# Gate and up weights of seven experts copied to bf16 in DRAM during attention

### What does this kernel compute?

```python
mod = (silu(c) @ wmod).reshape(B, 6, 1, -1)
sa, ca, ga, sb, cb, gb = (mod[:, i] for i in range(6))   # ga, gb: kept at 0.25 or more in size
h = layernorm(x) * (1 + ca) + sa
x = x + ga * attention(h, W_Q, W_K, W_V, W_O)
h = layernorm(x) * (1 + cb) + sb
ew, ei = top_k(h @ gate_w.T, 2);  ew = softmax(ew)
expert_out[e] = (silu(h @ w_gate[e].T) * (h @ w_up[e].T)) @ w_down[e].T
routed = sum over the two chosen experts of ew * expert_out
shared = (silu(h @ sh_gate.T) * (h @ sh_up.T)) @ sh_down.T
x = x + gb * (routed + sigmoid(h @ se_gate_w.T) * shared)
```

### What was edited?

A new DRAM tensor holds gate and up of experts 1 to 7 in bf16. 112 DMAs on GpSimd's queue, each from a 128 x 2048 f32 tile in DRAM to a bf16 tile in DRAM, are issued in heads 0 to 13: seven in each head beside transposes of the plan, and those that are left (14) at the end of head 13. Afterwards the ring `rD` loads these tiles from the copy; the first load of each expert waits for its copies. Gate and up of expert 0, all down weights and the shared expert are loaded as before.

```diff
-    def want(self, srcs):
-        self.pending.extend(srcs)
+    def want(self, srcs, waits=()):
+        self.pending.extend((x, dict(waits).get(i, ())) for i, x in enumerate(srcs))
         self._load()
...
-            self.ready.append(self.P.dma("gpsimd", self.bufs[i][:, :], self.pending.pop(0), self.sems[i], self.free[i]))
+            src, waits = self.pending.pop(0)
+            self.ready.append(self.P.dma("gpsimd", self.bufs[i][:, :], src, self.sems[i], self.free[i] + list(waits)))
...
+    d_wb = nc.dram_tensor("wbf", [NE - 1, 2 * HC, 128, DC * 128], BF16)
...
+    casts = [(e, hc, w) for e in range(1, NE) for hc in range(HC) for w in range(2)]
+    s_cast = [DSem(P, f"s_cast{e}") for e in range(1, NE)]
+    cast_t = {}
+
+    def cast_some(n):
+        for _ in range(min(n, len(casts))):
+            e, hc, w = casts.pop(0)
+            cast_t[e] = P.dma(G, d_wb[e - 1, 2 * hc + w, :, :], (d_wg, d_wu)[w][e, hc, :, :], s_cast[e - 1])
...
             fill.pull(total * GAP[it[0]] / GAPS)
+            if h < 14 and it[0] == "T" and it[1:] != (0, 0):
+                cast_some(1 if it[1] < 3 or it[2] % 2 == 0 else 0)
         if h < NH - 1:
             fill.drain()
+        if h == 13:
+            cast_some(len(casts))
...
             for hc in range(HC):
-                usrc += [d_wg[i, hc, :, :], d_wu[i, hc, :, :]]
+                if i == 0:
+                    usrc += [d_wg[i, hc, :, :], d_wu[i, hc, :, :]]
+                else:
+                    uwait[len(usrc) - 4] = uwait[len(usrc) - 3] = [cast_t[i]]
+                    usrc += [d_wb[i - 1, 2 * hc, :, :], d_wb[i - 1, 2 * hc + 1, :, :]]
             usrc += [d_wd[i, hc, :, :] for hc in range(HC)]
...
-    ring2.want(usrc[4:])
+    ring2.want(usrc[4:], uwait)
```

More of the change, by code:

```diff
@@ L929, in build_nc @@
     usrc = []
+    uwait = {}
     for kind, i in plan2:
```

### What did one profiled run look like?

How to read it: one execution, slowest core, us unless ns; L and a number is a source line. 1 busy time by engine, 2 the same in 40 slices (tenths; PEclk the granted TensorE clock), 3 DMA queues, 4 the chain that set the end, 5 groups by cost and what they waited for, 6 DMA issues and landing times.

```text
span 2339.5 us, 30266 instructions; the slowest of 8 cores (2326.7 to 2339.5 us)
## 1 busy us (share of the span) xinstructions
PE 1917.5 (82%) x11971; PEld 1105.4 (47%) x11971; DVE 778.7 (33%) x1445; ACT 464.6 (20%) x694; POOL 275.7 (12%) x465
## 2 busy tenths in 40 slices
PE   2459888889999989885287879999797797897698
PEld 1226555555555555553143435555453453544243
DVE  4450444444444444443256621111111011010077
ACT  2322222222222222231121110101111011011011
POOL 1110000000000000002000132211021121211111
PEclk9779999999999999998699999999898898998899
DMA  9994333343434343215953756999999999999977
GB/s 218 228 194 75 48 59 61 56 67 58 70 58 72 57 69 52 38 19 87 189 132 133 171 100 136 185 178 187 191 190 187 178 200 189 178 188 174 223 230 269
DMA packets 81361, 315.65 MB, mean 135 GB/s; under 512 B 12352, under 2 KB 12992, under 8 KB 73024
## 3 DMA queue, kind: packets, MB, share of 16 engines
q0 software_dynamic: 63936, 237.31, 59.7%
q1 hardware_dynamic: 17280, 76.34, 9.3%
HBM read 480.89 MB, written 42.60 MB: 224 GB/s over the span
## 4 chain that ended last, share of the span: by engine, by line
PE 59%; DMA 19%; DVE 9%; issue 6%; ACT 3%; another core or an unknown queue 2%; POOL 0%; DVEq 0%; SPq 0%; ACTq 0%; POOLq 0%
DMA rD<-wd 11%; PE pj L594 10%; PE sc L946 9%; PE sc L1127 6%; PE pj L560 6%; PE pj L576 5%; PE pj L1151 5%; DMA rA<-wmod 3%; PE sc L659 3%; PE pj L804 3%; PE pz L728 3%; DMA gy<-yd,slots 3%; PE pj L416 2%; PE pz L1151 2%
## 5 line engine op out<-in xcount | busy, mean ns | idle before, releaser
L1127 PE MATMUL sc<-xgT,rD 128*128 128x320 bf16 x2048 | 281.2, 300 | 1.3 <-DVE xgT L1099 1.3
L560 PE MATMUL pj<-hT,rA 128*128 128x512 bf16 x1024 | 272.2, 408 | 4.8 <-DVE hT L538 2.8
L666 DVE TENSOR_REDUCE negm<-sc 128x1 f32<-128x2048 f32 (+7 forms) x128 | 173.7, 1357 | 257.9 <-PE sc L662 257.9
L668 ACT ACTIVATE pb<-sc,negm 128x2048 bf16<-128x2048 f32 (+7 forms) x128 | 156.4, 1222 | 475.1 <-DVE negm L666 329.6
L594 PE MATMUL pj<-wv,hT 128*128 128x256 bf16 x2048 | 249.2, 273 | 0.0
L946 PE MATMUL sc<-h,rD 128*128 128x512 bf16 x1024 | 229.2, 386 | 18.7 <-issue 7.8
L1127 PEld LDWEIGHTS sc<-xgT,rD 128*128 128x128 bf16 x2048 | 201.0, 98 | 81.2 <-issue 1.4
L1151 PE MATMUL pj<-rD,acte 128*128 128x512 bf16 (+1 forms) x512 | 142.9, 420 | 93.5 <-DMA rD<-wd 86.4
L594 PEld LDWEIGHTS pj<-wv,hT 128*128 128x128 bf16 x2048 | 197.2, 98 | 25.7
L712 DVE COPY pt<-trf 128x1024 bf16<-128x1024 bf16 (+1 forms) x160 | 101.9, 637 | 244.2 <-PE trf L704 237.3
L416 PE MATMUL pj<-rA,silu_rep 128*128 128x512 bf16 x384 | 109.6, 415 | 72.4 <-DMA rA<-wmod 72.4
(11 more groups left out here) (131 smaller groups left out, 2009.7 us busy)
## 6 DMA issues: line engine op xcount, KB each, us to landing
rA<-wmod POOLq DMA_DIRECT2D x96, 512.0 KB, 15.1
rD<-wg POOLq DMA_DIRECT2D x64, 512.0 KB, 27.6
rD<-wu POOLq DMA_DIRECT2D x64, 512.0 KB, 25.6
rD<-wd POOLq DMA_DIRECT2D x64, 512.0 KB, 32.2
xl<-ximg SPq DMA_DIRECT2D x16, 1024.0 KB, 11.3
yd<-yp SPq DMA_DIRECT2D x32, 512.0 KB, 11.4
rA<-wk POOLq DMA_DIRECT2D x16, 512.0 KB, 6.3
rA<-wq POOLq DMA_DIRECT2D x16, 512.0 KB, 6.3
```

Of the source, the lines that this page charges most:

```text
L560: tm = P.op(T, lambda t, dc=dc, b=b, q=q: t.matmul(pj[:, b * 512:(b + 1) * 512], buf[:, dc * 128:(dc + 1) * 128], hT[:, dc * 2048 + q * 51 ...
L666: mx = P.op(V, lambda v: v.tensor_reduce(negm[:, l:l + 1], sc[:, c0:c0 + n], AX.X, ALU.max, negate=True), [ts, col_free[l]])
L668: ex = P.op(S, lambda s: s.activation(pb[i][:, 0:n], sc[:, c0:c0 + n], AF.Exp, bias=negm[:, l:l + 1], accum_out=lsum[:, l:l + 1]), [mx, pb ...
L1127: tm = P.op(T, lambda t, dc=dc, buf=buf, w=w: t.matmul(sc[:, 1024 + w * 512:1024 + w * 512 + CAP], buf[:, dc * 128:(dc + 1) * 128], xT[:, ...
```

### How fast was the old version?

| | |
|---|---|
| time, median of 3 runs | 2348.51 us (2344.47 to 2351.77) |
| the profiled execution's time | 2341.1 us |
| its span on the slowest core | 2339.5 us (cores: 2326.7 to 2339.5) |
| TensorE busy (PE) | 1917.5 us, 82% |
| VectorE, ScalarE, GpSimd busy | 778.7, 464.6, 275.7 us |
| mean granted TensorE clock, all cores | 0.913 to 0.918 |
| HBM read, written | 480.89 MB, 42.60 MB |

### What was expected?

The prediction took the kernel to be bound by its weight loads through the experts. From 2348.5 us it subtracted 86 and 5 us of waits and added 7 us for delays, about 2264 us; range 2240 to 2315 us in 8 of 10 cases.

### Did it help?

New time over old: 0.9639, so faster.

The changed kernel takes 2266.14 us (median), the kernel before 2348.72 us: ratio 0.9639, 95% interval 0.961 to 0.9669, that is 3.6% faster. The profiled execution ran 2264.96 us, with a span of 2263.4 us on its slowest core (core 4; before it was core 3).

The account below looks back on a forecast made before the run.

Parts of the forecast that it names:

- The bound among the experts: From expert 1 on, TensorE instead of the weight loads becomes the bound; nearly all 86.4 us of down-weight waits go.
- The transfers per cycle: Per cycle of an expert and a shared chunk, transfers fall from some 80 to 55 us, below TensorE's 78 us.
- The gain: Among the experts, 86 us of waits for down weights saved, plus 5 us of waits for shared down weights.
- The price of a copy: Under the heads, 3.1 us for each of 112 copies, 347 us of DMA, with over 500 us free.
- The charge at the end of the heads: 7 us lost to the last copies, queued shortly before the wo loads, and to late head loads.
- The way to slower: Copies at 6.2 us overfill the heads' free 520 us, ending near 2440 us; chance of slower by over 0.3%: 0.12.

### Why was the prediction right, and which of its terms were not?

The time, 2266 us, came out where it was forecast (2264 us), and the main cause is the one that was named: among the experts, gate and up tiles that are loaded as bf16 occupy the DMA engines about half as long, the loads fall below TensorE's own work, and TensorE becomes the bound. With the bf16 loads kept and nearly all copies left out (six experts then read another's weights), the kernel took 0.9439 of the time before; with the copies kept and f32 loads put back, it gained nothing and lost 42 us. That the sum came so close is luck: the gain from the experts on was set about 25 us too low (91 against 115.8 us) and the loss ahead of them about 33 us too low (7 against 39.7 us). Of the 84 us forecast this leaves 76 us, the difference of the two profiled executions; the medians differ by 82.6 us.

- **The bound among the experts: right.** TensorE's waits for down weights fell from 86.4 to 1.0 us, and a cycle of expert and shared chunk from 94.7 to 76.1 us; TensorE's work per cycle had been put at 78 us.
- **The transfers per cycle: direction right, size off.** The forecast was a fall from 80 to 55 us. By the DMA share over four cycles it was from 1.03 x 94.7 = 97.5 us to 0.92 x 76.1 = 70.0 us. The saving, 27.5 us for 16 tiles or 1.7 us a tile, is near the 1.6 us forecast; the sum had left out the stores of expert rows and the gathers, which share the engines (the hardware queue, which carries the stores, took 7 us a cycle). The margin below TensorE's 76.1 us is thus 6 us, not more than 20.
- **The gain: set too low, since the clock was left out.** The sum counted 86 us of idle time and 5 us of the tail. But the down matmuls also became shorter: 142.9 us busy for 512 of them before, 118.5 us after, 24.4 us less, with the granted clock of the stretch up from 0.90 to 1.00. The clock has two levels, 1.2 and 2.4 GHz, and 0.90 is a mixture of them: in before's fourth expert it was 1.00 of full speed (2.4 GHz) up to 1750 us, in the dense gate and up matmuls, 0.50 (1.2 GHz) from 1754 to 1772 us, when TensorE did single down matmuls between waits of 1.9 to 3.0 us and then the next ones in one piece, and 1.00 again from 1774 us. After the change it worked without such waits. The Trainium skill, "TensorE: Matmul & The Clock Gate", section "HAM oscillation — how this bites in real kernels", tells of the same double cost of waiting for DMA; the trace agrees in that both costs are there. The waits fell by 85.4 us and the matmuls by 24.4 us, together 109.8 us of the 115.8 us gained from the experts on; the waits for the shared down weights gave 3.7 us more (18.1 to 14.4), near the 5 us that the forecast gave these.
- **The price of a copy: set a third too low.** It was taken over from a cast load into SBUF, 3.1 us. A kernel with all 112 copies and one with only 16 of them differ by 4.57 us of all DMA engines a copy; 112 of them come to 512 us, which just fits where 347 us had been expected to fit with ease. A cast load reads 1.05 MB of HBM in 3.1 us, 338 GB/s; a copy reads 1.05 MB and writes 0.52 MB in 4.57 us, 344 GB/s; the plain f32 transfers moved 351 GB/s. So these averages fit a price by the bytes that a transfer reads and writes in HBM, with the cast or without. The Trainium skill, "HBM Reference", section "Specifications (TRN2)", gives some 358 GB/s per core when both cores of a stack are busy, by which a copy would take an estimated 4.4 us; the trace agrees. The price is that of busy cores, though. If the cores' spans are taken to start together, the trace after has 80 packets of copies that ran while only the next core (0 beside 1, 2 beside 3, and so on) moved next to nothing: they took 2.6 us on average, against 4.45 us for the 12430 that ran beside busy cores. No run separated the bytes from the cast.
- **The charge at the end of the heads: the step that failed.** For the copies that stand in the queue ahead of the loads of wmod (modulation weights) and wo (output projection) the sum charged 7 us, and the experts began 39.7 us late. The mechanism was named, its size was not: 19 copies were issued between 1013 and 1031 us, one of them took 83.4 us to land, and the loads issued behind them came late. When the first of these wmod loads was issued, at 1070.0 us, ten copies were still on their way; the last packet of a copy ended at 1114.0 us, and the load landed at 1117.8 us. TensorE waited 34.0 us for it, from 1084 us on, and the next wmod load, issued at 1079.69 us, landed some 42 us after its issue, where before this step took 7 us. The output projection began 33.1 us later (1210.0 against 1176.9 us). The Trainium skill, "DMA: Bandwidth & Descriptors", section "SWDGE vs HWDGE vs iDMA", says that only one software queue is allocated; the trace agrees in that loads issued after the copies landed after them. With eight copies in each head and no burst, nothing else changed, the waits for wmod were 55.1 us against 85.0 us, as with hardly any copy (55.4 us), and the time 0.9456 of before. The rest of the 39.7 us, 6.6 us, lies at the router, in a stop that other kernels show as well (see the last section).
- **The way to slower did not come.** It was that a copy takes twice a cast load, 6.2 us, and that the copies then overfill the heads. At 4.57 us they fill them, with a DMA share of 1.02 from 600 to 1000 us in the kernel without the burst, and TensorE's work in them is still not held up.

### What carries over to other kernels?

As an estimate where all cores are busy, price a transfer by the bytes that it moves at both ends in HBM: here a copy that narrows weights from f32 to bf16 inside DRAM cost one and a half cast loads (4.57 against 3.1 us) and saved about half of one per later read (1.7 us), so for weights that are read once it pays only where idle DMA time lies under work that is bound elsewhere. Count that idle time, and spread the copies over it evenly: the same 112 copies cost nothing that could be measured when spread, and 30 us and more when 19 of them were issued within 18 us just ahead of loads that TensorE was about to need. And where a stage waits for DMA in short pieces, add to the idle time what the clock gives back: here 24 us on top of 86.

### What did the runs show of the hardware that was not expected?

- Loads under the heads took longer with the copies in their queue (the K weights 10.3 instead of 6.3 us to land, median; 24.9 us from 600 to 1000 us in the kernel without the burst), and TensorE noticed none of it: no wait for them is named from 175 to 1060 us in the profile after, nor in that of the kernel without the burst, whose DMA share is 1.02 from 600 to 1000 us. The ring loads ahead of the need, which fits this.
- At the router, VectorE, ScalarE and TensorE stop together on some cores, VectorE for up to 24 us, and the profile names only "remote" (another core or an unknown queue) as what ended it: 22.6 us on core 4 after, 16.4 us on core 3 before, none on core 0 after. In each profile the cores that show it lie on one die (1 to 3 before, among 4 to 7 in the others). The time from the first output projection matmul to the experts' first gate matmul, which holds this stop, varies from 256 to 276 us from core to core, in the kernel with hardly a copy as well (258 to 280 us) and in the one before (259 to 272 us). So the stop does not need the copies; its cause stays open.
- The kernel before took 2348.7 us in its first measurement and 2364.05 us beside the experiments. The kernel there with f32 loads and all copies waits 89 to 108 us for wd, by core, and the one before 83 to 92 us in its first measurement; no trace of the kernel before was taken beside the experiments, so that these waits explain the 15 us is not shown.
